# A recommender tower: the gathered rows leave SBUF directly, stacked high parts stay in PSUM, and unit 1c is contracted unsplit

**Profiler page.** The page is one execution under the profiler, slowest core; times in us unless marked ns, Lnnn a source line. Parts: engine busy times, 40 slices in busy tenths (PEclk is TensorE's granted clock), DMA queues, the critical chain, the costliest instruction groups (busy, mean ns, idle before and its releaser), DMA issues.

```text
span 1342.5 us, 14145 instructions
## 1 busy us (share of the span) xinstructions
PE 1251.4 (93%) x3892; PEld 725.6 (54%) x3892; DVE 1184.4 (88%) x630; ACT 596.0 (44%) x578; POOL 974.1 (73%) x516
## 2 busy tenths in 40 slices
PE   2789999999999999999998999999999899999999
PEld 1345555555555555555555555555555555555555
DVE  1689999989899999999998999999999899999992
ACT  1234444444444444444443444444444344444462
POOL 6387777777777777877777877877778677777440
PEclk9899999999999999999999999999999999999999
DMA  5966667766666776656677666667766656776600
GB/s 163 218 188 177 176 180 218 220 182 179 167 163 193 220 220 187 184 174 176 172 212 205 185 178 179 172 186 220 218 178 186 180 144 197 220 210 180 183 25 1
DMA packets 72881, 242.03 MB, mean 180 GB/s; under 512 B 18666, under 2 KB 36479, under 8 KB 52746
## 3 DMA queue, kind: packets, MB, share of 16 engines
q1 hardware_dynamic: 61610, 239.25, 63.5%
q0 software_dynamic: 11264, 2.70, 2.4%
HBM read 236.73 MB, written 5.12 MB: 180 GB/s over the span
## 4 chain that ended last, share of the span: by engine, by line
DVE 32%; issue 24%; DMA 18%; POOL 12%; SPq 7%; PE 5%; ACT 2%; DVEq 1%; POOLq 0%; ACTq 0%
DVE prod L462 22%; DMA x_spread<-x_rows 12%; POOL pool_lo L275 6%; POOL gathered L290 5%; SPq L371 5%; DVE own_lo L470 5%; DVE stacked L477 5%; DMA x_rot<-x_rows 3%; DMA x_rows<-leaving 2%; PE ps L624 1%; DMA gathered<-table,rows_sb 1%; ACT stacked L725 1%; PE ps L629 0%; PE ps L631 0%; PE ps L630 0%
## 5 line engine op out<-in xcount | busy, mean ns | idle before, releaser
L462 DVE TENSOR_TENSOR prod<-x_spread,ps 128x2048 f32<-128x2048 f32 (+1 forms) x352 | 719.3, 2089 | 90.6 <-ACT ps L722 64.3
L275 POOL TENSOR_TENSOR pool_lo<-prod,pool_hi 128x2048 fp32r<-128x2048 f32 x128 | 584.0, 4563 | 197.7 <-ACT pool_hi L725 197.5
L624 PE MATMUL ps<-prod,w_sb 128*128 128x512 f32 (+1 forms) x1408 | 641.8, 601 | 18.9 <-DVE prod L462 17.8
L290 POOL DMA_INDIRECT gathered<-table,rows_sb x352 | 382.1, 1086 | 124.7 <-issue 97.2
L624 PEld LDWEIGHTS ps<-prod,w_sb 128*128 128x128 f32 (+1 forms) x1408 | 264.7, 191 | 309.5 <-issue 263.5
L725 ACT ACTIVATE pool_hi<-prod 128x2048 fp32r<-128x2048 f32 x128 | 244.8, 1912 | 304.9 <-DVE prod L462 304.8
L629 PE MATMUL ps<-pool_lo,w_hi 128*128 128x512 f32 x512 | 235.7, 460 | 8.6 <-POOL pool_lo L275 8.4
L631 PE MATMUL ps<-pool_hi,w_hi 128*128 128x512 f32 x512 | 201.8, 394 | 0.0
L630 PE MATMUL ps<-pool_hi,w_lo 128*128 128x512 f32 x512 | 201.0, 393 | 0.0
L725 ACT ACTIVATE own_hi<-prod 117x1536 fp32r<-117x1536 f32 x64 | 108.9, 1701 | 163.8 <-DVE prod L462 163.7
L477 DVE TENSOR_TENSOR stacked<-prod,stacked 64x512 fp32r<-64x512 f32 x64 | 161.0, 2516 | 5.6 <-ACT stacked L725 1.4
(11 more groups left out here) (57 smaller groups left out, 430.4 us busy)
## 6 DMA issues: line engine op xcount, KB each, us to landing
x_spread<-x_rows SPq DMA_DIRECT2D x288, 256.0 KB, 7.2
x_spread<-x_rows SPq DMA_DIRECT2D x128, 512.0 KB, 7.6
x_rot<-x_rows SPq DMA_DIRECT2D x32, 936.0 KB
x_rot<-x_rows SPq DMA_DIRECT2D x32, 702.0 KB
x_spread<-x_rows SPq DMA_DIRECT2D x32, 384.0 KB, 4.4
x_spread<-x_rows SPq DMA_DIRECT2D x64, 192.0 KB, 5.1
x_rep<-x_rows SPq DMA_DIRECT2D x32, 234.0 KB
gathered<-table,rows_sb POOLq DMA_INDIRECT x352, 2.7
```

The costliest lines, as they stand in the source:

```text
L275: nc.gpsimd.tensor_tensor(pool_lo[:, i, 0:end - first, :], prod[:, slot(t, unit), 0:end - first, :], pool_hi[:, i, 0:end - first, :].bitca ...
L290: nc.gpsimd.indirect_dma_start(gathered[:, DIM * j:DIM * (j + 1)], None, table[:, :], bass.IndirectOffsetOnAxis(ap=rows_sb[:, j:j + 1], ax ...
L462: last = nc.vector.tensor_tensor(prod[0:rows, slot(t, unit), c - first:c - first + m, :], left(rows, c, m), right(rows, c, m), ALU.mult)
L624: mm = nc.tensor.matmul(out_ps, w_native[rows, c - native_first, :], prod[rows, slot(t, unit), c - first, :], start=begin, stop=finish)
```

**Timings so far.**

| | value |
|---|---|
| median of three runs | 1343.71 us |
| profiled execution: its own time | 1344.36 us |
| its span | 1342.5 us |
| mean granted clock of TensorE | 0.991 |
| PE busy | 1251.4 us (93%) |
| VectorE busy | 1184.4 us (88%) |
| GpSimd busy | 974.1 us (73%) |
| ScalarE busy | 596.0 us (44%) |
| DMA | 242.03 MB, mean 180 GB/s; queue q1 fills 63.5% of 16 engines' span |

**Reference program.**

```python
e = stack([tbl_f[ids[:, f]] for f in range(39)], axis=1)        # 1024 x 39 x 16
x0 = xk = e
for W, b in ((w0, b0), (w1, b1), (w2, b2)):                     # 39 x {39, 64, 64} x 128
    z = relu(einsum('bhd,bkd,hks->bsd', x0, xk, W) + b[None, :, None])
    # layers 0 and 1: the first 64 of 128 outputs are the next xk, the rest goes to `direct`
    # layer 2: all 128 go to `direct`
logit = sum(concatenate(direct, axis=1), axis=-1)               # 1024 x 256
h = relu(concatenate([logit, dense_ctx], axis=1) @ W_top1 + b_top1)
y = relu(h @ W_top2 + b_top2) @ W_top3
...
```

**Modification.** Three things change. First, `leaving` and ScalarE's copy into it are gone. The gather now fills one of two halves of `gathered` (even and odd tiles) over 128 partitions and ten slots instead of 117 partitions and eleven, and the writes to DRAM read it directly: three of them, of which only one writes its rows twice. The gathers stand at other places between GpSimd's low parts, and the write of tile t+2 comes first among SyncE's steps of a turn. Second, the upper half of a stacked high part goes to PSUM in a copy of its own, and the low part is computed from there. Third, unit 1c is NATIVE instead of OWN: no high and low parts, and four float32 chunks for TensorE.

```diff
-    "1a": ... "1c": (OWN, 8, 12), ...
+    "1a": ... "1c": (NATIVE, 8, 12), ...
-SPLIT = [3, 12, 8]
+SPLIT = [3, 8, 8]
...
+        stacked_ps, stacked_ps_end = ps[HALF:P, 7, :], ps[HALF:P, 0, :]
...
             def stacked_low_parts(t, unit):
-                dve.wait_ge(hi_ready, count(HIGHS, t, unit))
+                dve.wait_ge(stacked_hi_ready, 2 * count(HIGHS, t, unit, (STACKED,)))
                 nc.vector.tensor_tensor(stacked[HALF:P, :], prod[HALF:P, slot(t, unit[0] + "e"), UNIT - 1, :],
-                                        stacked[HALF:P, :].bitcast(F32), ALU.subtract).then_inc(own_lo_ready, 1)
+                                        stacked_ps_end if t is END else stacked_ps, ALU.subtract
+                                        ).then_inc(own_lo_ready, 1)
...
                 form(t, t + 1, "1d", x1)
-                low_parts(t, "1c")
                 form(t, t + 1, "1e", x1)
...
                 if kind == STACKED:
-                    dst, src = stacked[:, :], prod[:, slot(t, formed), UNIT - 1, :]
+                    src = prod[:, slot(t, formed), UNIT - 1, :]
+                    copy((stacked_ps_end if t is END else stacked_ps).bitcast(F32R), src[HALF:P, :]
+                         ).then_inc(stacked_hi_ready, 1)
+                    copy(stacked[0:HALF, :], src[0:HALF, :]).then_inc(stacked_hi_ready, 1)
+                    return
...
-            def take_x0(tile, first=False):
-                act.wait_ge(tile_gathered, 16 * SLOTS * (tile + 1))
-                if not first:
-                    act.wait_ge(x0_written, 16 * GROUPS * tile)
-                copy(leaving[:], gathered[:]).then_inc(leaving_ready, 1)
...
-            def turn(t, writes):
+            def turn(t):
                 copy_rep(t + 1)
                 high_parts(t, "0a", GP)
                 outputs1(t, t)
                 high_parts(t, "2b")
-                if writes:
-                    take_x0(t + 2)
                 factor1(t)
                 high_parts(t, "2d")
                 direct0(t + 1)
                 high_parts(t, "1b")
                 high_parts(t, "2s")
-                high_parts(t, "1c")
                 high_parts(t, "1d")
...
+            EARLY, MIDWAY = 7, 9
+            def turn(t, half):
                 low_parts(t, "2b")
-                pool.wait_ge(leaving_ready, t + 3)
-                look_up(t + 3)
-                gather(0, 1)
+                gather(t + 3, 1 - half, EARLY, MIDWAY)
                 low_parts(t, "2d")
                 low_parts(t, "1b")
-                gather(1, 3)
+                gather(t + 3, 1 - half, MIDWAY, SLOTS)
+                rows_free(t + 4, half)
+                look_up(t + 4, half)
                 low_parts(t, "1d")
-                gather(3, SLOTS)
+                gather(t + 4, half, 0, EARLY)
...
+            def write_x0(tile, half):
+                sp.wait_ge(tile_gathered[half], 8 * SLOTS * (tile - half + 2))
+                n = SLOTS * DIM
+                sp.dma_start(x0_rows(tile, 0, [[n, HALF], [FIELDS * TILE, 2], [1, n]]),
+                             gathered[0:HALF, half, :].unsqueeze(1).to_broadcast([HALF, 2, n])).then_inc(x0_written[half], 16)
+                sp.dma_start(x0_rows(tile, HALF * n, [[n, FULL - HALF], [1, n]]), gathered[HALF:FULL, half, :]
+                             ).then_inc(x0_written[half], 16)
+                rest = FIELDS * TILE - FULL * n
+                sp.dma_start(x0_rows(tile, FULL * n, [[rest, 1], [1, rest]]), gathered[FULL:FULL + 1, half, 0:rest]
+                             ).then_inc(x0_written[half], 16)
...
-            def reload(t):
-                for letter in "bacd":
+            def reload(t, half):
+                write_x0(t + 2, half)
+                for letter in SPREAD:
                     reload_spread(t, letter)
-                write_x0(t + 2)
-                reload_spread(t, "e")
-                reload_rotations(t, t, 2)
+                reload_rotations(t + 2, half)
```

More of the change, by code:

```diff
@@ L24 @@
 GP = GROUPS * FIELDS
-SLOTS = -(-SAMPLES // GROUPS)
-LAST_SLOTS = SAMPLES - (GROUPS - 1) * SLOTS
+SLOTS = -(-FIELDS * SAMPLES // P)
+FULL = FIELDS * SAMPLES // SLOTS
 ROTATIONS = FIELDS // 2 + 1
@@ L39 @@
     "0a": (OWN, 0, 3), "0b": (NATIVE, 3, C0),
-    "1a": (NATIVE, 12, 16), "1b": (POOL, 0, 4), "1c": (OWN, 8, 12), "1d": (POOL, 4, 8),
+    "1a": (NATIVE, 12, 16), "1b": (POOL, 0, 4), "1c": (NATIVE, 8, 12), "1d": (POOL, 4, 8),
     "1e": (NATIVE, 16, C1 - 1), "1s": (STACKED, C1 - 1, C1),
@@ L59 @@
           ["2b", "2a", "2d", "2c", "2e"])
-HIGHS = (["0a", "1b", "1c", "1d", "1s"],
-         ["0a", "2b", "2d", "1b", "2s", "1c", "1d", "1s"],
+HIGHS = (["0a", "1b", "1d", "1s"],
+         ["0a", "2b", "2d", "1b", "2s", "1d", "1s"],
          ["2b", "2d", "2s"])
-OWN_LOWS = (["0a", "1c", "1s"],
-            ["0a", "2s", "1c", "1s"],
+OWN_LOWS = (["0a", "1s"],
+            ["0a", "2s", "1s"],
             ["2s"])
@@ L106 @@
 TOP_LOADS = 11
+WRITES = 3
 M1 = H1 // P
@@ L125, in tower @@
         x0_dram = nc.dram_tensor("x0_rows", [1 + TILES * 2 * FIELDS, TILE], F32, kind="Internal").ap()
[L127 to L131, removed]
+        ids_sb = sb("ids_sb", [P, TILES * SLOTS], I32)
+        offsets_sb = sb("offsets_sb", [P, SLOTS], I32)
+        rows_sb = sb("rows_sb", [P, 2, SLOTS], I32)
+        gathered = sb("gathered", [P, 2, SLOTS * DIM])
         x0_rep = sb("x0_rep", [GP, TILE])
@@ L216, in tower @@
         rows_seen = sem("rows_seen")
-        tile_gathered = sem("tile_gathered")
-        leaving_ready = sem("leaving_ready")
-        x0_written = sem("x0_written")
+        tile_gathered = [sem("tile_gathered_" + half) for half in ("even", "odd")]
+        x0_written = [sem("x0_written_" + half) for half in ("even", "odd")]
         rep_loaded = sem("rep_loaded")
@@ L236, in tower @@
         hi_ready = sem("hi_ready")
+        stacked_hi_ready = sem("stacked_hi_ready")
         own_lo_ready = sem("own_lo_ready")
@@ L272, in low_parts @@
                 i = POOL_LOWS[0 if t is START else 1].index(unit) % POOL_RING
-                pool.wait_ge(hi_ready, count(HIGHS, t, unit))
+                pool.wait_ge(hi_ready, count(HIGHS, t, unit, (OWN, POOL)))
                 nc.gpsimd.tensor_tensor(pool_lo[:, i, 0:end - first, :], prod[:, slot(t, unit), 0:end - first, :],
@@ L277, in low_parts, with look_up @@
                                         ).then_inc(pool_lo_ready, 1)
-            def look_up(t):
-                nc.gpsimd.tensor_tensor(rows_sb[:], ids_sb[:, bass.ds(t * SLOTS, SLOTS)], offsets_sb[:],
+            def look_up(tile, half):
+                nc.gpsimd.tensor_tensor(rows_sb[:, half, :], ids_sb[:, bass.ds(tile * SLOTS, SLOTS)], offsets_sb[:],
                                         ALU.add).then_inc(rows_ready, 1)
-                pool.wait_ge(rows_ready, t + 1)
-                pool.sem_inc(rows_seen, 1)
@@ L287, in gather @@
-            def gather(first, end):
+            def gather(tile, half, first, end):
+                if first == 0:
+                    pool.wait_ge(rows_ready, tile + 1)
+                    pool.sem_inc(rows_seen, 1)
                 for j in range(first, end):
                     nc.gpsimd.indirect_dma_start(
-                        gathered[:, DIM * j:DIM * (j + 1)], None, table[:, :],
-                        bass.IndirectOffsetOnAxis(ap=rows_sb[:, j:j + 1], axis=0),
-                    ).then_inc(tile_gathered, 16)
@@ L295, in _, with rows_free @@
-            pool.wait_ge(ids_loaded, 32)
[L296 to L301, removed]
+                        gathered[:, half, DIM * j:DIM * (j + 1)], None, table[:, :],
+                        bass.IndirectOffsetOnAxis(ap=rows_sb[:, half, j:j + 1], axis=0),
+                    ).then_inc(tile_gathered[half], 16)
+            def rows_free(tile, half):
+                pool.wait_ge(x0_written[half], 8 * WRITES * (tile - half))
@@ L302, in _ @@
+            EARLY, MIDWAY = 7, 9
+            pool.wait_ge(ids_loaded, 32)
+            for tile in range(2):
+                look_up(tile, tile)
+                gather(tile, tile, 0, SLOTS)
+            rows_free(2, 0)
+            look_up(2, 0)
             low_parts(START, "1b")
-            pool.wait_ge(leaving_ready, 2)
-            look_up(2)
-            gather(0, 2)
+            gather(2, 0, 0, SLOTS)
+            rows_free(3, 1)
+            look_up(3, 1)
             low_parts(START, "1d")
-            gather(2, SLOTS)
@@ L308, in _ @@
-            with pool.Fori(0, TILES - 3) as t:
+            gather(3, 1, 0, EARLY)
+            def turn(t, half):
                 low_parts(t, "2b")
-                pool.wait_ge(leaving_ready, t + 3)
-                look_up(t + 3)
-                gather(0, 1)
+                gather(t + 3, 1 - half, EARLY, MIDWAY)
                 low_parts(t, "2d")
                 low_parts(t, "1b")
-                gather(1, 3)
+                gather(t + 3, 1 - half, MIDWAY, SLOTS)
+                rows_free(t + 4, half)
```

(78 more changed lines are left out.)

**Outcome.** The kernel now needs 3.2% less time.

The changed kernel takes 1299.42 us (median of four, 1298.19 to 1305.19), the kernel before on the same chip 1343.51 us. The ratio is 0.9678, with a 95% interval of 0.964 to 0.9716. It is faster by 44 us, and the forecast was 67.

What follows compares the result with a forecast made beforehand. VectorE set the turn before, TensorE after: 37.3 us a turn, 2.0 to 2.1 less. 31 turns give 64 us, the prologue 2 to 3 more: 1343.7 less 67 is 1277 us, range 1255 to 1308.

Steps and rivals of the forecast that it cites:

- VectorE's low parts: VectorE: stacked low parts with one operand in PSUM fall to about 0.65 us each, 3.7 us less per turn.
- TensorE takes over: TensorE's work, 36.8 us a turn before and 37.4 after (0.65 new), sets the turn once VectorE is relieved.
- The waits on loads: Waits on spread loads, which come sooner after each other in a turn: 0.2 us allowed per turn.
- an overcount: TensorE's summed work per turn counts the starts of units a little too much; no size given.
- The turn before: Main loop before the change: 39.3 us a turn, from x_rep copies starting between 28.7 and 1247.3 us, 31 turns.
- The prologue: Work ahead of the main loop: 2 to 3 us less.
- The rival: Stacked subtraction stays 2.5 us, x_spread loads set VectorE's pace, TensorE carries 0.65 us more: about 1356 us; slower 0.06.

**Why the prediction came out as it did.**

The kernel got faster mainly because VectorE no longer waits for GpSimd in its stacked low parts. With the stacked high part put back in SBUF alone, the kernel took 1332.9 us where the changed one, by its ratio to the kernel before, comes to 1303.8 on the same chip: 29 of the 44 us. With the gather, its copy and the writes put back alone it took 1322.7 us, 19 of the 44 (the parts overlap, so they add up to a little more than the whole). With unit 1c split again it took 1305.3 us: that part brought nothing.

**VectorE's low parts, right.** The prediction was that a stacked low part would fall from 2.5 us to about 0.65; it gave the wait for GpSimd as what the timeline suggests. It fell to 0.69. The timeline of the kernel before shows the wait:

```profile
67.28 5.47 DVE L477 TENSOR_TENSOR stacked<-prod,stacked 64x512 fp32r<-64x512 f32 x1 [0.70 <-ACT stacked L725]
67.68 4.52 POOL L275 TENSOR_TENSOR pool_lo<-prod,pool_hi 128x2048 fp32r<-128x2048 f32 x1
```

The low part is recorded from 0.4 us ahead of GpSimd's subtraction and ends at 72.75 us, 0.55 us behind the end of it, which is about the time that its elements need. It is the longest of 64, and all 64 overlap a subtraction of GpSimd and end 0.53 to 0.56 us behind it. With the high part put back in SBUF in the changed kernel, 63 of 64 did so again, and the one that met no subtraction took 0.69 us with both operands in SBUF. That shows the wait, and not only suggests it. In the changed kernel the same operation runs in the middle of one:

```profile
624.73 4.59 POOL L279 TENSOR_TENSOR pool_lo<-prod,pool_hi 128x2048 fp32r<-128x2048 f32 x1 [1.61 <-ACT pool_hi L747]
627.05 0.69 DVE L500 TENSOR_TENSOR stacked<-prod,ps 64x512 fp32r<-64x512 f32 x1
```

The Trainium skill, page "SBUF — State Buffer", section "Who interferes with whom", says that a VectorE instruction with two SBUF inputs contends with a GpSimd instruction that reads SBUF, and one with at most one SBUF input, outside the 2-port performance modes, does not. Both traces agree: 2.03 to 5.47 us in the 64 low parts before, which all overlap a subtraction, and 0.69 us in all 64 after, of which 57 overlap one.

**TensorE takes over, right.** TensorE's turn was summed to 37.4 us, and 37.3 was taken for the whole turn with the loads allowed for. Turns without a stall take 37.24 us, and with half of the spread loads' bytes left out (1287.9 us in all) all 30 turns take 37.07 to 37.31, with TensorE busy 300.00 of 300 us. The float32 chunks of unit 1c cost about the 0.65 us a turn that was added for them: with 1c split again the four shortest turns take 36.39 to 36.70 us.

**The waits on loads, undersized.** This is the step that failed, and the largest part of what is missing: 0.2 us a turn was allowed for waits on loads, and even that was then netted away against an overcount. The stalls of TensorE at unit 0b (units are named by layer and letter; this is the second of layer 0, contracted in float32) are 0.39 us in the mean and up to 1.5 in one turn, 11.8 us over 30 turns. With half the bytes of the spread loads left out the kernel took 10 us less. The prediction looked at the loads' length in a turn but did not close their loop, the chain that leads from one turn's loads through the work waiting for them to the next turn's. In the turn after 604.49 us it reads, in the changed kernel's timeline:

```profile
609.77 7.41 SPq L394 DMA_DIRECT2D x_spread<-x_rows  x12
...
620.34 6.68 DVE L485 TENSOR_TENSOR prod<-x_spread,ps 128x2048 f32<-128x2048 f32 x3 [1.52 <-DMA x_spread<-x_rows]
...
624.99 0.36 SPq L390 DMA_DIRECT2D x_spread<-x_rows  x1
...
637.03 1.75 DVE L485 TENSOR_TENSOR prod<-x_rot,ps 117x1536 f32<-117x1536 f32 x1 [0.91 <-DMA x_rot<-x_rows]
640.40 2.29 DVE L485 TENSOR_TENSOR prod<-x_rot,ps 117x2048 f32<-117x2048 f32 x1 [1.62 <-DMA x_rot<-x_rows]
642.61 1.75 DVE L493 TENSOR_TENSOR own_lo<-prod,own_hi 117x1536 fp32r<-117x1536 f32 x1
644.28 8.94 DVE L485 TENSOR_TENSOR prod<-x_spread,ps 128x1024 f32<-128x1024 f32 x5
```

The spread loads are issued once 2b is formed (609.77). VectorE waits 1.52 us for one of them before it forms 1b, 2e and 1c (620.34); once 2e is formed the queue goes on with e's spread loads (624.99), x0_rep and the two x0_rot. x0_rot for 0b, the last of them, has landed at 640.40, 30.6 us after the start; then VectorE forms 0b, makes 0a's low part and forms 2b again, and the next spread loads go out at 647.7. That loop is 37.9 us in this turn, hardly longer than TensorE's 37.2. Before, a turn took 39.2 us, and TensorE's recorded waits for 0b's products were 0.5 us in 30 turns: the loop did not bind then. So two loops of nearly equal length now bound the kernel. That fits what shorter TensorE work (1c split, 1305.3 us) and an earlier start of the loop (two gathers ahead of 1d's low part in the prologue, 1302.9 us) brought: nothing.

**The turn before, oversized.** The base of the sum was 39.31 us a turn, taken from the first to the last copy of x_rep; the first of those intervals belongs to the prologue. The loop's own 30 turns took 39.17 us. This and a rounding of the difference (2.0 us a turn by its own terms, 64 us taken for 31 turns) account for some 6 of the 21 us by which the spans' difference of 46 misses the 67 forecast. Turns of 37.61 us in place of 37.3 account for 9 more, and the prologue for 5 to 6.

**The prologue, wrong in sign.** It was put at 2 to 3 us less. The first copy of x_rep does start 3.3 us sooner (25.4 against 28.7 us), but the loop's first 0b starts 2.9 us later, since TensorE waits 8.0 us for 1d's low part behind ten gathers. Two of those gathers ahead of it and eight behind moved the first 0b 9.7 us forward and the kernel's time not measurably (1302.9 us against 1303.8). The wait is real, but curing it in that way is worth nothing: the gathers then delay 2b's low part, and the first turn takes 44.4 us.

**The rival, not met.** The way to a slower kernel was that the stacked subtraction stays at 2.5 us and the loads set the pace. Its first half failed (0.69 us); loads made TensorE wait in 13 of 30 turns, but never for more than 1.5 us.

**What to carry to other kernels.**

Before an engine is relieved, close the other loops of a turn and write down their lengths: the gain ends at the longest of the rest, and two of nearly equal length give the relief back piece by piece. Where a VectorE operation with both operands in SBUF takes several times what its elements need, compare its end with that of the GpSimd operation beside it: if the distance is the same every time (0.55 us here), it is waiting, and one operand in PSUM is worth trying. Take a loop's period between two turns well inside the loop, and check each part of a change by undoing it alone: contracting 1c unsplit added TensorE work here for no gain.

**What the runs showed of the hardware.**

A stacked low part of 512 elements a partition took 2.0 to 5.5 us with both operands in SBUF where it overlapped a subtraction of GpSimd, and ended 0.53 to 0.57 us behind it in all 127 cases of two kernels. It took 0.69 us where it met none (once), and 0.69 us with one operand in PSUM, subtraction or not. The low part of 1c, with four times the elements and both operands in SBUF, took 2.29 us where GpSimd was in no subtraction or began one only as it ended, and 3.76 us once in the prologue, where it started 1.6 us ahead of the end of one.

A change from float32 to float32r matmuls cost TensorE nothing or almost nothing. In the changed kernel's timeline successive float32r matmuls start 0.23 us apart and float32 ones 0.43 us (the 16 of the first row below, whose last lasts 0.59).

```profile
610.10 7.03 PE L646 MATMUL ps<-prod,w_sb 128*128 128x512 f32 x16
616.56 0.79 PE L651 MATMUL ps<-pool_lo,w_hi 128*128 128x512 f32 x1
617.19 0.39 PE L652 MATMUL ps<-pool_hi,w_lo 128*128 128x512 f32 x1
617.42 0.40 PE L653 MATMUL ps<-pool_hi,w_hi 128*128 128x512 f32 x1
```

The first float32r matmul seems to hold TensorE for 0.63 us. But its recorded start is only 0.02 us behind that of the last float32 one (616.54): the two together take 0.65 us, which is 0.43 and 0.22. Behind the float32 matmuls from 619.73 us the same sum is 0.78, 0.12 us more. A single start in the records can mislead; sums over several matmuls do not.
